# Leaf signs computed inside a factorisation, and a shorter sign chain for eigenvectors, in an eight-core graph-network kernel on Trainium2

## The chip, the cores and the metric

The kernel runs on the eight cores of one Trainium2 chip. Every core runs the same program; the 128 samples are split into 16 for each core, and the eigenvectors of the one 120x120 Laplacian are computed by every core for itself. The metric is the device time in microseconds of the slowest core.

## The reference

A layer norm with ReLU of `x` (128 samples, 120 nodes, 512 features) is followed by a graph block, and its result is added to `x`. Cut to what matters here:

```
degv = A.sum(0) + A.sum(1) - diag(A)
Ln = dinv[:, None] * (diag(degv) - A) * dinv[None, :]      # 120 x 120
_, U = eigh(Ln)                                            # all eigenvectors, with their signs
h = relu(einsum('vn,bvd->bnd', U, features) @ W1 + b1)
out = h @ W2 + b2                                          # then a non-local block on out:
g, theta, phi = maxpool2(conv(out, g_w)), conv(out, th_w), maxpool2(conv(out, ph_w))
y = softmax(theta @ phi) @ g ;  z = batchnorm(conv(y, wo_w)) + out
result = einsum('nv,bvd->bnd', U, z) + z
```

The sign of each eigenvector changes the result, so the kernel has to give each column of U the sign that the reference's eigensolver gives it.

## The kernel before

The program is written in one function, `gnn_block`, with one block of code for each engine; each engine runs its own list in order, and the engines meet at semaphores. There are three phases.

1. The matrix is built and reduced to tridiagonal form in 118 steps; beside it the leaf problem (a 15x15 corner of the tridiagonal matrix) is swept 48 times on one partition, and TensorE, ScalarE and GpSimd compute layer norm and the first product for the 16 samples.
2. The eigenvalues are bracketed by `bisect`, one eigenvalue on each of 120 partitions, and then found, with their vectors, in two rounds of `factors` (two-sided factorisation of the shifted matrix; entries along the free axis) and `twisted` (the vector and its refinement). This is work of VectorE alone, and it is a chain of small operations.
3. The signs: the *leaf chain* works out from the records of the 48 sweeps the sign that the leaf solver gives (one number, `lf[500]`), on one or 15 partitions and with seven trips over TensorE. The *eigenvector chain* works out, for each eigenvector, the sign that a divide-and-conquer solver would give it from the values of the vector at the seven cuts between leaves of 15 entries. `dgs` (sign and scale on a diagonal) and `uiT` (U plus the identity) follow, then the phase over the 16 samples, in which TensorE is the busiest.

Names. `ch` and `lc` are two counters of finished VectorE operations, each with a semaphore of its own (`s_v`, in the trace `vector_step`; and `leaf_step`): `mark` lets an operation count, `wait` holds the queue until all marked ones are done (`wait(back=1)`: all but the last), `link` is mark and wait. `TS`, `TT` and `STT` are an operation with one tensor, with two, and with two and a scalar. In `factors`, L658, L660 and L662 are the three operations of a *product step* (15 of them, on 128x32), and L666 to L672 the *scalar chain*, 26 operations of 2 or 4 elements, each linked to the one before it. L674 to L676 make `PP` and its reciprocal `rP`. In the sign section (L1079 to L1354) operations of `ch` and `lc` alternate by hand. `RW`, `PK`, `PO`, `PB`, `PC` and `lf` belong to the leaf chain, `sgn` to the eigenvector chain; `t0`, `lam` and `half` are columns of `bi`. On TensorE L1982 turns the sweeps' records, L1990 spreads the wide row of weights, L1997 sums each of four segments, L2001 and L2003 turn the results, L2008 spreads the leaf's sign, L1986 turns the vectors (`z`), L1987 spreads the largest eigenvalue (`lam`), L1993 and L2012 multiply them.

Of the kernel before, what the change touches and what calls it, by code (L numbers as in the profile page):

```python
# [95 lines left out]
def gnn_block(nc, x, adj, W1, b1, W2, b2, g_w, g_b, th_w, th_b, ph_w, ph_b, wo_w, wo_b,  # L96
              bn_gamma, bn_beta, bn_mean, bn_var, consts, out):
    _, at = shape_constants()
    with ExitStack() as ctx:
# [116 lines left out]
        sgn = sb("sgn", P, 128)  # L216
        Yt = sb("Yt", P, N)
# [44 lines left out]
        s_setv = sem("setup_on_dve")  # L262
        s_bn = sem("batch_norm_ready")
# [157 lines left out]
        def _(dve):  # L421
# [221 lines left out]
            def factors(a):  # L643
# [9 lines left out]
                for i in range(RUN):  # L653
# [22 lines left out]
                ch.link(dve.reciprocal(rP[:, :, :], PP[:, :, :]))  # L676
# [387 lines left out]
            ch.mark(TT(reach, reach, reach, ALU.mult))  # L1064
# [9 lines left out]
            ch.link(STT(out=move, in0=below_, scalar=reach, in1=move, op0=ALU.is_le, op1=ALU.mult))  # L1074
# [3 lines left out]
            al, z = ev[:, 0, 0:N], ev[:, 5, 0:N]  # L1078
# [7 lines left out]
            rows_ = RW[:, :, 0:SWEEPS]  # L1086
            fr, act_, aa = rows_[:, 0], rows_[:, 3], rows_[:, 2]
            lc.mark(dve.tensor_tensor_scan(RW[:, 4, 0:SWEEPS], fr, fr, 0.0, ALU.add, ALU.bypass))
            ch.mark(dve.tensor_reduce(sgn[:, 0:8], al.rearrange("p (c i) -> p c i", i=LEAF), AX, ALU.add))
            lc.wait()  # L1090
            lc.mark(TT(rows_[:, 4], rows_[:, 4], fr, ALU.subtract))
            ch.wait()
            ch.mark(dve.tensor_tensor_scan(sgn[:, 8:16], sgn[:, 0:8], sgn[:, 0:8], 0.0, ALU.add, ALU.bypass))
            lc.wait()
            lc.mark(TS(act_, rows_[:, 4], LEAF - 2.5, None, ALU.is_lt))
            zc = z.rearrange("p (c i) -> p c i", i=LEAF)
            ac = a.rearrange("p (c i) -> p c i", i=LEAF)
            ec = e.rearrange("p (c i) -> p c i", i=LEAF)
            eN = an.rearrange("p (c i) -> p c i", i=LEAF)
            inA, E, zA, zB, c_, aE7, dA, dB, ndef, sg7, rz, thr = (sgn[:, 16 + 7 * i:23 + 7 * i] for i in range(12))  # L1100
# [1061 lines left out]
```

## Time and profile before

| | |
|---|---|
| median of 3 runs | 727.66 us (727.51 to 728.11) |
| the profiled execution | 727.55 us |
| its span, slowest core (core 3) | 725.7 us (all cores 724.3 to 725.7) |
| VectorE busy | 650.8 us, 90% |
| TensorE busy | 399.8 us, 55% |
| ScalarE, GpSimd busy | 247.3 us, 280.1 us |
| from the start of L1079 to that of `dgs`, L1356 | 551.94 to 572.18 us |

The span runs from the first to the last instruction of a core; the execution's own time is 1.9 us more. Times in the rows are microseconds from the start of the span. A busy time is that of one operation from start to end; operations of one engine overlap, so the next can start before an operation has ended.

### The profile page before, as it was taken

What the parts mean: (1) busy time and instruction counts of PE and PEld (TensorE: products, weight loads), DVE (VectorE), ACT (ScalarE), POOL (GpSimd) and SP (SyncE); (2) the same over time, 40 slices, a digit from 0 to 9 for tenths busy, and PEclk for the clock granted to TensorE, in tenths of its full rate; (3) what the DMA queues carried; (4) which work ended last, traced back from release to release, by engine and by line L of the source; (5) the groups of instructions that cost most, each with busy time, mean ns of one, the idle gap of its engine ahead of it and who ended that gap; (6) DMA issues with size and microseconds to landing.
All of it is one profiled execution on the core that took longest, in us unless ns stands there. A gap on an engine that the chain in (4) does not pass through costs nothing.

```text
span 725.7 us, 13959 instructions; the slowest of 8 cores (724.3 to 725.7 us)
## 1 busy us (share of the span) xinstructions
PE 399.8 (55%) x2444; PEld 319.0 (44%) x2444; DVE 650.8 (90%) x4720; ACT 247.3 (34%) x965; POOL 280.1 (39%) x1166
## 2 busy tenths in 40 slices
PE   4992047776665544433323604671001299999996
PEld 3881036665555433322212503450001177787774
DVE  6788999999999999999998999999998668888883
ACT  1220013343434333333432214971000045554552
POOL 1661036666666655555555001331000024444332
PEclk9999999999999999999999999985555589999997
DMA  4000000000000000000000001330000002212121
GB/s 92 1 2 0 0 2 0 3 2 1 3 0 2 3 1 2 2 1 2 3 1 2 0 14 33 91 83 0 0 0 0 0 2 74 63 55 56 55 65 46
DMA packets 9404, 13.87 MB, mean 19 GB/s; under 512 B 2666, under 2 KB 3298, under 8 KB 9315
## 3 DMA queue, kind: packets, MB, share of 16 engines
q1 hardware_dynamic: 9315, 12.97, 6.8%
q14 instruction: 69, 0.57, 0.2%
q8 instruction: 20, 0.33, 0.2%
HBM read 9.03 MB, written 3.93 MB: 18 GB/s over the span
## 4 chain that ended last, share of the span: by engine, by line
DVE 51%; PE 23%; issue 18%; ACT 3%; DMA 2%; POOL 2%; POOLq 0%; DVEq 0%; ACTq 0%; SPq 0%
PE bank L2021 10%; DVE F L984 3%; DVE yv L951 3%; DVE bank L942 2%; DVE bank L972 2%; DVE bank L935 2%; PE bank L2086 2%; DMA xin<-in_x_dram 2%; DVE q L989 2%; DVE lf L773 2%; DVE qg L1003 2%; DVE nw L976 2%; DVE k L998 2%; DVE rv L960 1%; DVE Qs L540 1%
## 5 line engine op out<-in xcount | busy, mean ns | idle before, releaser
L1513 ACT ACTIVATE sq<-bank 119x1 f32<-119x1 f32 (+58 forms) x118 | 19.6, 166 | 255.4 <-PE bank L1888 255.4
L1896 PE MATMUL bank<-F,yv 119*119 119x2 f32 (+58 forms) x236 | 42.8, 250 | 104.0 <-DVE yv L951 102.5
L1896 PEld LDWEIGHTS bank<-F,yv 119*119 119x119 f32 (+58 forms) x236 | 32.5, 192 | 125.1 <-DVE yv L951 125.0
L1868 PE MATMUL bank<-C,F 118*118 118x118 f32 (+58 forms) x236 | 53.5, 322 | 34.4 <-DVE F L979 32.2
L1707 POOL TENSOR_TENSOR colp<-LQ,RPS 118x1 f32<-118x1 f32 (+58 forms) x117 | 21.8, 187 | 104.5 <-ACT RPS L1475 104.4
L1807 POOL TENSOR_TENSOR outL<-outA,outH 121x512 fp32r<-121x512 f32 x16 | 20.7, 1291 | 106.1 <-DVE outH L433 106.1
L1793 POOL TENSOR_TENSOR prn<-pr,rsum 128x512 f32<-128x512 f32 x32 | 33.2, 1057 | 55.9 <-DVE rsum L1423 55.9
L1868 PEld LDWEIGHTS bank<-C,F 118*118 118x118 f32 (+58 forms) x236 | 32.2, 190 | 44.5 <-DVE F L979 42.0
L1876 PE MATMUL bank<-C,F 118*118 118x118 f32 (+58 forms) x236 | 51.4, 313 | 0.0
L1892 PE MATMUL bank<-F,LQ 119*119 119x1 f32 (+58 forms) x236 | 40.5, 240 | 0.0
L1901 PE MATMUL bank<-C,cols 118*118 118x1 f32 (+58 forms) x234 | 40.2, 240 | 0.1
L1483 ACT ACTIVATE RXS<-bank,qg 118x118 f32<-118x118 f32 (+58 forms) x118 | 35.6, 301 | 11.2 <-DVE qg L1003 9.6
L1695 POOL TENSOR_TENSOR xsb<-SB,F 119x1 f32<-119x1 f32 (+58 forms) x118 | 21.8, 184 | 43.0 <-DVE SB L957 39.5
L1650 ACT ACTIVATE pr<-bank,nmax 128x256 f32<-128x256 f32 x64 | 29.6, 476 | 24.7 <-DVE nmax L1416 24.7
L1888 PE MATMUL bank<-F 119*119 119x4 f32 (+58 forms) x236 | 36.3, 223 | 2.1 <-DVE F L474 1.0
L1892 PEld LDWEIGHTS bank<-F,LQ 119*119 119x119 f32 (+58 forms) x236 | 37.2, 212 | 0.0
L1888 PEld LDWEIGHTS bank<-F 119*119 119x119 f32 (+58 forms) x236 | 34.7, 199 | 5.4 <-DVE F L474 1.3
L1475 ACT ACTIVATE RPS<-bank,F 118x118 f32<-118x118 f32 (+58 forms) x118 | 36.2, 307 | 1.7 <-PE bank L1868 1.4
L1876 PEld LDWEIGHTS bank<-C,F 118*118 118x118 f32 (+58 forms) x236 | 36.8, 210 | 0.0
L1901 PEld LDWEIGHTS bank<-C,cols 118*118 118x118 f32 (+58 forms) x234 | 36.0, 208 | 0.3
L1710 POOL TENSOR_TENSOR LQ<-LQ,RPS 117x117 f32<-117x117 f32 (+58 forms) x118 | 35.9, 304 | 0.3 <-ACT RPS L1475 0.3
L1719 POOL TENSOR_TENSOR LQ<-LQ,RXS 117x117 f32<-117x117 f32 (+58 forms) x118 | 35.7, 303 | 0.4 <-ACT RXS L1483 0.4
(596 smaller groups left out, 1724.7 us busy)
## 6 DMA issues: line engine op xcount, KB each, us to landing
xin<-in_x_dram SPq DMA_DIRECT2D x16, 240.0 KB, 2.8
xres<-in_x_dram SPq DMA_DIRECT2D x16, 240.0 KB, 3.4
out_dram<-res SPq DMA_DIRECT2D x16, 240.0 KB, 2.7
w_sb<-in_L_gnn_W_dram SPq DMA_DIRECT2D x2, 256.0 KB
C<-consts_dram SPq DMA_DIRECT2D x1, 326.0 KB, 4.0
gwb<-in_L_gnn_g_w_dram SPq DMA_DIRECT2D x1, 60.0 KB
thb<-in_L_gnn_th_w_dram SPq DMA_DIRECT2D x1, 60.0 KB
phb<-in_L_gnn_ph_w_dram SPq DMA_DIRECT2D x1, 60.0 KB
```

The costliest lines, as they stand in the source:

```text
L1475: act.activation(RPS[0:n, k % 2, 0:n], bank[0][0:n, 0:n], ACT.Copy, scale=F[0:n, 3 * k + 3:3 * k + 4]).then_inc(s_rx, 1)
L1483: act.activation(RXS[0:n, k % 2, 0:n], RX[k % 2][0:n, 0:n], ACT.Copy, scale=qg[0:n, k:k + 1]).then_inc(s_rx, 1)
L1710: pool.tensor_tensor(A1[r, r], A1[r, r], RPS[r, par, r], ALU.subtract).then_inc(s_Aq, 1)
L1719: pool.tensor_tensor(A1[r, r], A1[r, r], RXS[r, par, r], ALU.subtract).then_inc(s_A, 1)
L1793: pool.tensor_tensor(prn[:, half_, :], pr[:, half_, :], rsum[:, par, half_].unsqueeze(2).broadcast_to([P, DC // 2, HALF]), ALU.mult).then_ ...
L1868: mm(bank[0][0:n, 0:n], spread(F[0:n, 3 * k + 4:3 * k + 5], n), ident[0:n, 0:n], start=True, stop=True).then_inc(s_row, 1)
L1876: mm(RX[k % 2][0:n, 0:n], spread(F[0:n, 3 * k + 3:3 * k + 4], n), ident[0:n, 0:n], start=True, stop=True).then_inc(s_xrow, 1)
L1888: mm(bank[3][0:m, 0:4], spread(x_k, m), F[0:m, 3 * k:3 * k + 4], start=True, stop=True).then_inc(s_dx, 1)
L1892: mm(bank[7][0:m, 0:1], LQ[0:m, 0:m], x_k, start=True, stop=True).then_inc(s_ax, 1)
L1896: mm(bank[4][0:m, k:k + 129:128], spread(yv[0:m, k:k + 1], m), F[0:m, 3 * k + 2:3 * k + 4], start=True, stop=True).then_inc(s_dy, 1)
L1901: mm(bank[5][0:m, k:k + 1], spread(cols[0:m, k:k + 1] if k >= 1 else LQ[0:m, m - 1:m], m), ident[0:m, m - 1:m], start=True, stop=True).the ...
L2021: l_ = mm(to, a[p], b[q], start=start and i == 0, stop=stop and i == 2)
```

## The change

The leaf chain becomes a generator, `leaf_signs`, whose parts are issued one at a time by `beside()` from within `factors`: in both rounds after each operation of the scalar chain (26 places), in the second round also in each of the 15 product steps. What is left after the second `factors` is issued in one piece ahead of `twisted`. A bare `yield` leaves a place empty, where the chain has to wait for TensorE. Its result has a semaphore of its own, `s_ls`, and TensorE's list is put in the order in which things now come. The eigenvector chain is written anew with merged operations (both sides of a cut in one operation of 14 elements, fewer steps for the path to each cut, the sum as a dot product) and waits for named operations. `factors` adds 1e-37 to `PP` ahead of the reciprocal, in an operation of its own. Cut to its core:

```
+            def beside():
+                next(signs, None)
-            def factors(a):
+            def factors(a, beside_products):
...
                         ch.mark(TT(zs_[:, (i + 1) % 2, :, :], ZZ[:, i + 1, :, :], at_(NE, i + 1), ALU.mult))
+                    if beside_products:
+                        beside()
                     ch.wait(back=1 if i + 1 < RUN else 0)
                     ch.mark(TT(ZZ[:, i + 2, :, :], zt[:, :, :], zs_[:, i % 2, :, :], ALU.add))
...
                 for b in range(1, RUNS - 1):
-                    ch.link(TT(ry[:, 0, :, :], ends[:, :, :, b, 0], RR[:, :, b].unsqueeze(1).broadcast_to([P, 2, 2]), ALU.mult))
+                    ch.mark(TT(ry[:, 0, :, :], ends[:, :, :, b, 0], RR[:, :, b].unsqueeze(1).broadcast_to([P, 2, 2]), ALU.mult))
+                    beside()
+                    ch.wait()
...
-                ch.link(dve.reciprocal(rP[:, :, :], PP[:, :, :]))
+                ch.link(TS(rP[:, :, :], PP[:, :, :], 1e-37, None, ALU.add))
+                ch.link(dve.reciprocal(rP[:, :, :], rP[:, :, :]))
...
+            def leaf_signs():
...
+                TT(aa, act_, aa, ALU.subtract).then_inc(s_lp, 1)
+                yield
+                yield
+                yield
+                dve.wait_ge(s_lq, 1)
+                lc.mark(dve.tensor_copy(PO[0:LEAF, :, :], bank[5][0:LEAF, 0:128].rearrange("p (g s) -> p g s", g=2)[:, :, 0:SWEEPS]))
+                yield
...
+                dve.tensor_tensor(lf[:, 500:501], sgnS, fac, ALU.mult).then_inc(s_ls, 1)
+                yield
+                yield
+                yield
+                dve.wait_ge(s_tb, 2)
+                lc.mark(dve.tensor_copy(sgn[0:N, 120:121], bank[3][0:N, 0:1]))
+                yield
+            signs = leaf_signs()
...
-            factors(a)
+            factors(a, False)
...
-            factors(a)
+            factors(a, True)
+            for _ in signs:
+                pass
             twisted(N, e, an, REFINE[1], DD[:, 0, :], False)
...
+            done("gaps", TS(dAB, dAB, lam, None, ALU.subtract))
+            done("masses", dve.tensor_reduce(sgn[:, 0:8], al.rearrange("p (c i) -> p c i", i=LEAF), AX, ALU.add))
+            done("ends_A", TT(zAB[:, 0, :], ec[:, 0:7, LEAF - 1], zc[:, 0:7, LEAF - 2], ALU.mult))
+            need("gaps")
+            done("rgaps", dve.reciprocal(dAB, dAB))
...
+            done("dot", dve.tensor_tensor_reduce(sg7, sg7, reach[:, 0:7], 1.0, 0.0, ALU.mult, ALU.add, t0))
+            need("c01")
+            done("c01", TT(c01[0:N], c01[0:N], c00[0:N], ALU.mult))
+            need("c01")
+            done("t0", STT(out=t0[0:N], in0=t0[0:N], scalar=-2.0, in1=c01[0:N], op0=ALU.mult, op1=ALU.add))
+            need("t0")
+            done("t0", TS(t0[0:N], t0[0:N], 0.0, 2.0, ALU.is_ge, ALU.mult))
+            need("t0", "rz")
+            done("t0", TS(t0[0:N], t0[0:N], -1.0, rz[0:N], ALU.add, ALU.mult))
+            need("t0")
             TS(dgs[0:N, :], ident[0:N, 0:N], t0[0:N], None, ALU.mult).then_inc(s_setv, 1)
```

First place: VectorE, the last links of the scalar chain of the second `factors` and what follows. `ry`, `rr` and `RR` are the chain's, `RW` and `lf` the leaf chain's. The kernel before:

```order
L671 RECIPROCAL rr<-ry 128x2 [waits vector_step]
L672 SCALAR_TENSOR_TENSOR RR<-rr,ry 128x2 [waits vector_step]
L669 TENSOR_TENSOR ry<-ZZ,RR 128x4 [waits vector_step]
L670 TENSOR_TENSOR ry<-ry,ZZ 128x4 [waits vector_step]
L671 RECIPROCAL rr<-ry 128x2 [waits vector_step]
L672 SCALAR_TENSOR_TENSOR RR<-rr,ry 128x2 [waits vector_step]
L674 TENSOR_TENSOR PP<-ZZ,RR 128x256 [waits vector_step]
L675 SCALAR_TENSOR_TENSOR PP<-PP,ZZ 128x256 [waits vector_step]
L676 RECIPROCAL rP<-PP 128x256 [waits vector_step]
```

The kernel after, at the same place (its lines L681 to L690 are the scalar chain, L694 to L697 make `PP` and `rP`):

```order
L1226 SCALAR_TENSOR_TENSOR lf<-lf 1x15
L684 TENSOR_TENSOR ry<-ry,ZZ 128x4 [waits vector_step]
L794 ISA lf<-lf 1x15
L794 ISA lf 1x1
L687 RECIPROCAL rr<-ry 128x2 [waits vector_step]
L1231 TENSOR_REDUCE lf<-lf 1x1 [waits leaf_step]
L690 SCALAR_TENSOR_TENSOR RR<-rr,ry 128x2 [waits vector_step]
L1234 TENSOR_SCALAR lf<-lf 1x15 [waits leaf_step]
L694 TENSOR_TENSOR PP<-ZZ,RR 128x256 [waits vector_step]
L695 SCALAR_TENSOR_TENSOR PP<-PP,ZZ 128x256 [waits vector_step]
L696 TENSOR_SCALAR rP<-PP 128x256 [waits vector_step]
L697 RECIPROCAL rP<-rP 128x256 [waits vector_step]
```

Behind each link stands one leaf operation, with a wait of its own where it needs the leaf operation before it; `PP` now has one more operation between it and the reciprocal.

Second place: VectorE, the end of the second `factors` and the start of `twisted` (L721) in the kernel after; in the kernel before `twisted` follows at once.

```order
L1291 TENSOR_SCALAR lf<-lf 1x1 [waits leaf_step]
L1294 TENSOR_SCALAR lf<-lf 1x1 [waits leaf_step]
L1297 TENSOR_SCALAR lf<-lf 1x1 [waits leaf_step]
L1300 TENSOR_TENSOR lf<-RW,lf 1x1 [waits leaf_step]
L1305 COPY sgn<-bank3 120x1 [waits leaf_results_turned_and_spread]
L721 TENSOR_TENSOR ev<-ev 128x120 [waits vector_step]
L722 TENSOR_TENSOR XB<-ev,DD 128x120 [waits vector_step]
```

The first five rows are the last of the 28 instructions of the leaf chain that now stand here; the fifth waits for TensorE (L2070 in the list below). The last two are the first of `twisted`.

Third place: TensorE, from the turning of the records on. The kernel before:

```order
L1982 MATMUL bank5<-C,RS 15x48
L1986 MATMUL bank1<-C,ev 120x120 [waits setup_on_dve]
L1987 MATMUL bank7<-bi,C 128x1
L1990 MATMUL bank6<-RW,C 15x147 [waits sweeps_joined_on_dve]
L1993 MATMUL bank2<-QT,Yt 120x120 [waits vectors_turned_and_multiplied]
L1997 MATMUL bank5<-PK,C 15x1 [waits sweeps_joined_on_dve] x4
L2001 MATMUL bank3<-PK,C 1x48 [waits sweeps_joined_on_dve]
L2003 MATMUL bank3<-C,PC 1x15 x3
L2008 MATMUL bank3<-lf,C 120x1 [waits setup_on_dve]
L2012 MATMUL bank1<-dgs,UR 120x120 [waits vectors_turned_and_multiplied,setup_on_dve]
L2015 MATMUL bank5<-uiT,id1 121x120 [waits folded_weights_ready,setup_on_dve]
```

The kernel after:

```order
L2052 MATMUL bank5<-C,RS 15x48
L2055 MATMUL bank6<-RW,C 15x147 [waits sweeps_joined_on_dve]
L2059 MATMUL bank5<-PK,C 15x1 [waits sweeps_joined_on_dve] x4
L2063 MATMUL bank3<-PK,C 1x48 [waits sweeps_joined_on_dve]
L2065 MATMUL bank3<-C,PC 1x15 x3
L2070 MATMUL bank3<-lf,C 120x1 [waits leaf_sign_ready]
L2074 MATMUL bank1<-C,ev 120x120 [waits setup_on_dve]
L2075 MATMUL bank7<-bi,C 128x1
L2077 MATMUL bank2<-QT,Yt 120x120 [waits vectors_turned_and_multiplied]
L2081 MATMUL bank1<-dgs,UR 120x120 [waits vectors_turned_and_multiplied,setup_on_dve]
L2084 MATMUL bank5<-uiT,id1 121x120 [waits folded_weights_ready,setup_on_dve]
```

The products of the leaf chain now stand ahead of the turning of the vectors, `ev`, and the leaf's sign has a semaphore of its own.

## Rows read from the trace of the kernel before

**Rows 1.** The page: span, and busy time of each engine.
```profile
span 725.7 us, 13959 instructions; the slowest of 8 cores (724.3 to 725.7 us)
PE 399.8 (55%) x2444; PEld 319.0 (44%) x2444; DVE 650.8 (90%) x4720; ACT 247.3 (34%) x965; POOL 280.1 (39%) x1166
```

**Rows 2.** Windows: stretch, busy us of each engine, TensorE's clock, DMA share, GB/s.
```profile
519.14:526.41 7.27, 0.00 (x0) 0.00 (x0) 6.73 (x47) 0.00 (x0) 0.00 (x0) 0.50 0.00 1
526.41:531.57 5.16, 0.00 (x0) 0.00 (x0) 4.27 (x27) 0.00 (x0) 0.00 (x0) 0.50 0.00 0
...
552.13:572.18 20.05, 3.89 (x22) 2.34 (x22) 16.28 (x141) 0.75 (x3) 0.00 (x0) 0.50 0.00 0
572.18:725.70 153.52, 141.39 (x742) 109.82 (x742) 114.44 (x215) 70.12 (x225) 57.33 (x63) 0.92 0.18 49
```

**Rows 3.** Waits from 552 to 575 us: who waited for whom.
```profile
PE bank L2008 <- DVE lf L1341: 7.7, 1, 7.7
```

**Rows 4.** Timeline of VectorE, second scalar chain: start, busy, operation.
```profile
526.61 0.16 DVE L667 SCALAR_TENSOR_TENSOR RR<-rr,ZZ 128x2 f32<-128x2 f32 x1
526.81 0.16 DVE L669 TENSOR_TENSOR ry<-ZZ,RR 128x4 f32<-128x4 f32 x1
```

**Rows 5.** Timeline of VectorE, a product step of the second factorisation.
```profile
520.10 0.19 DVE L658 TENSOR_TENSOR zt<-ZZ,DD 128x32 f32<-128x32 f32 x1
...
520.33 0.19 DVE L662 TENSOR_TENSOR ZZ<-zt,zs_ 128x32 f32<-128x32 f32 x1
520.55 0.19 DVE L658 TENSOR_TENSOR zt<-ZZ,DD 128x32 f32<-128x32 f32 x1
```

**Rows 6.** Lines of VectorE by form, and its timeline at `PP`.
```profile
L551 DVE TENSOR_SCALAR Qs<-Qs 128x1920 f32<-128x1920 f32 x1 | 1.2, 1159 | 0.0
...
L511 DVE TENSOR_SCALAR nE<-nE 128x120 f32<-128x120 f32 x1 | 0.2, 216 | 0.0
...
531.57 0.42 DVE L674 TENSOR_TENSOR PP<-ZZ,RR 128x256 f32<-128x256 f32 x1
```

**Rows 7.** Timeline of VectorE, sign section: first and last of 42 starts.
```profile
563.92 0.16 DVE L1259 TENSOR_TENSOR lf<-lf 1x15 f32<-1x15 f32 x1
...
567.86 0.15 DVE L1322 TENSOR_TENSOR lf<-lf 1x1 f32<-1x1 f32 x1
```

**Rows 8.** Timeline of VectorE, last part of the leaf chain.
```profile
565.39 0.16 DVE L426 CUSTOM_DVE_ANT_0 junk<-lf 1x15 f32<-1x15 f32 x1
...
569.75 0.15 DVE L1341 TENSOR_TENSOR lf<-RW,lf 1x1 f32<-1x1 f32 x1
570.64 0.16 DVE L1346 COPY sgn<-bank 120x1 f32<-120x1 f32 x1 [0.75 <-PE bank L2008]
```

**Rows 9.** Timelines of VectorE and TensorE: round trips, and TensorE's last products.
```profile
553.15 0.20 DVE L1107 TENSOR_TENSOR RW<-RW 1x48 f32<-1x48 f32 x1
554.10 0.25 DVE L1110 COPY PO<-bank 15x96 f32<-15x96 f32 x1 [0.76 <-PE bank L1990]
...
556.95 0.21 DVE L1153 TENSOR_SCALAR PK<-PK 15x12 f32<-15x12 f32 x1
...
557.46 0.16 DVE L1158 RECIPROCAL PC<-bank 15x1 f32<-15x1 f32 x1 [0.19 <-PE bank L1997]
...
561.57 0.14 DVE L1221 TENSOR_SCALAR PC<-PC 15x1 f32<-15x1 f32 x1
...
562.28 0.19 DVE L1232 COPY lf<-bank 1x45 f32<-1x45 f32 x1 [0.47 <-PE bank L2003]
...
495.28 0.34 PE L1982 MATMUL bank<-C,RS 48*15 48x48 f32 x2 [2.51 <-ACT id L1610]
```

**Rows 10.** Timelines of VectorE and ScalarE: edges of the section, copy to `UR`.
```profile
551.94 0.15 DVE L1079 TENSOR_SCALAR bi<-bi 128x1 f32<-128x1 f32 x1
...
572.18 0.28 DVE L1356 TENSOR_SCALAR dgs<-C,bi 120x120 f32<-120x120 f32 x1
...
554.79 0.27 ACT L1619 ACTIVATE UR<-bank 120x120 f32<-120x120 f32 x1 [1.88 <-PE bank L1993]
```

More of the change, by code:

```diff
@@ L1046, in _ @@
+            signs = leaf_signs()
             runs_begin()
-            is_low, is_high, centre, quarter, reach, step_, middle, move, below_ = (bi[:, i:i + 1] for i in range(14, 23))
+            is_low, is_high, centre, quarter, reach_, step_, middle, move, below_ = (bi[:, i:i + 1] for i in range(14, 23))
             ch.mark(TT(is_high, is_high, is_low, ALU.subtract))
@@ L1079, in _ @@
             TS(half, t0, 0.5, None, ALU.mult).then_inc(s_setv, 1)
             dve.wait_ge(s_setv, 5)
[L1086 to L1091, printed above, removed]
@@ L1092, in _ @@
-            ch.wait()
[L1093 to L1100, printed above, removed]
@@ L1182, in _ @@
-            ch.wait()
-            ch.mark(TT(zA, zA, inA, ALU.mult))
-            lc.wait()
-            TS(Wx[:, 2 * SEG + 1:3 * SEG + 1], oW[:, part], Wx[:, 2 * SEG:2 * SEG + 1], None,
-               ALU.mult).then_inc(s_lp, 1)
-            ch.wait()
-            ch.mark(TT(zA, zA, zB, ALU.add))
-            dve.wait_ge(s_lq, 4)
-            lc.mark(dve.reciprocal(PC[0:LEAF, 4:5], bank[5][0:LEAF, 128:129]))
-            ch.wait()
-            ch.mark(absolute(zA, zA))
-            end = Wx[:, 3 * SEG:3 * SEG + 1]
@@ new lines, in _ @@
+            done("turned", TT(c_, c_, zc[:, 1:8, 0], ALU.mult))
+            need("rgaps", "ends_B")
+            done("ends", TT(zAB, zAB, dAB, ALU.mult))
+            need("mass")
+            done("inA", TS(ia[:, 0, :], sgn[:, 8:15], half, None, ALU.is_gt))
+            need("turned")
+            done("sum", TT(c_, c_, zc[:, 0:7, LEAF - 1], ALU.add))
+            need("ends")
+            done("differ", TT(chosen, zAB[:, 0, :], zAB[:, 1, :], ALU.subtract))
+            need("inA")
+            done("nA", TS(ia[:, 1, :], ia[:, 0, :], -1.0, 1.0, ALU.mult, ALU.add))
@@ new lines, in _ @@
+            need("differ")
+            done("masked", TT(chosen, chosen, ia[:, 0, :], ALU.mult))
+            done("first", TS(c00, z[:, 0:1], 0.0, 2.0, ALU.is_ge, ALU.mult))
+            need("masked")
+            done("chosen", TT(chosen, chosen, zAB[:, 1, :], ALU.add))
+            need("first")
+            done("first", TS(c00[0:N], c00[0:N], -1.0, sgn[0:N, 120:121], ALU.add, ALU.mult))
+            need("sum")
+            done("size", absolute(dAB[:, 0, :], c_))
+            need("chosen")
@@ new lines, in _ @@
+            done("larger", absolute(chosen, chosen))
+            need("larger")
+            done("larger", TT(chosen, chosen, dAB[:, 0, :], ALU.max))
+            done("sign", TS(sg7, c_, 0.0, -0.5, ALU.is_ge, ALU.add))
+            dve.wait_ge(s_setup, 2)
+            done("rz", dve.reciprocal(rz, bi[:, 7:8]))
+            need("larger")
+            done("weight", TT(chosen, chosen, aE7, ALU.mult))
+            dve.wait_ge(s_lam, 1)
+            done("thr", TS(thr, bank[7][:, 0:1], bi[:, 7:8], 8.0 * EPS * 0.5 ** 0.5, ALU.mult, ALU.mult))
@@ L1983, in _ @@
                              ident[0:SWEEPS, 0:SWEEPS])
-            z, lam = ev[0:N, 5, 0:N], bi[0:N, 5:6]
-            pe.wait_ge(s_setv, 5)
-            pe.transpose(bank[1][0:N, 0:N], z, ident[0:N, 0:N]).then_inc(s_ur, 1)
-            mm(bank[7][:, 0:1], last[0:N, :], lam, start=True, stop=True).then_inc(s_lam, 1)
             pe.wait_ge(s_lp, 1)
```

518 lines of the change are left out of this document (270 added, 248 removed).

## The prediction

> **What bounds the kernel now.** I read the page first for shares: VectorE is busy 650.8 of 725.7 us, and it is the only engine that matters between the loading phase and the per-batch phase [rows 1]. Then I cut the stretch around the change into pieces with the view of windows [rows 2]. What the reader is to see: in the scalar chain of the second factorisation (526.41 to 531.57) and in the sign section (552.13 to 572.18) TensorE is nearly or wholly idle while VectorE works or waits, and everything after 572.18, 153.5 us, is the per-batch phase, which can't begin before the eigenvectors have their signs. The waits say the same: TensorE waits 7.7 us for the one scalar `lf` that L1341 writes [rows 3]. So each microsecond taken from VectorE's queue between 488 and 572 us should move the end by a microsecond. Last I read the timeline instruction by instruction, for the pitch (start to start) of each kind of neighbour.
>
> Three pitches carry the rest:
> - A small operation that waits for the one right before it starts 0.20 us after it, though it is busy 0.16 [rows 4].
> - Neighbours that do not wait for each other start 0.10 to 0.12 us apart: a product step is zt, zs, ZZ, with ZZ 0.23 us after zt and the next zt 0.22 after ZZ, 0.45 us in all [rows 5]. In the sign section, where two independent chains already alternate, 41 successive starts take 3.94 us, 0.096 each, so a pair fits in 0.19 us [rows 7].
> - A round trip over TensorE costs 0.95 us for the wide row (L1107 to L1110), 0.51 for a segment (L1153 to L1158), and 0.71 for the last one (L1221 to L1232) [rows 9].
>
> **The sign section.** It lasts from the start of L1079 at 551.94 to that of `dgs` at 572.18 [rows 10]: 20.24 us. In it two chains share the queue: the leaf chain (`lc`, 84 operations on one or 15 partitions, the longer one, with seven trips over TensorE) and the eigenvector chain (`ch`). The change takes the leaf chain out whole, except for what does not fit in the factorisations, and the eigenvector chain is left with 37 instructions (counted in the order). Of the 37 steps from the first of them to `dgs`, six wait for the instruction right before them, at 0.20 us: 1.2 us. The other 31 have something in between; at 0.096 they take 3.0 us. I add 0.3 us for those that read a scalar per partition or reduce over 120 elements and end later than the rest (my allowance), and 0.2 us from L1079 to the first: 4.7 us. Bounds: all of them at 0.096 us, 3.8 us; all at 0.20, 7.6 us. The value lies near the low end because the rows of the same interleaved code did. The section gives back 20.24 - 4.7 = **15.5 us**.
>
> The edit costs nothing on TensorE, if cover holds: `uiT` needs `bank[2]` and the copy `UR`, which now ends at 554.79 + 0.27 = 555.06 [rows 10], 2.9 us after 552.13. Both depend on `z` alone, and in the new order they are no longer queued behind the wide row, so they come a little earlier; `dgs` comes 4.5 us after 552.13. So 1.6 us of cover is left. Were it gone, each tenth would go straight on the path.
>
> **What comes back in the tail.** The order shows 25 leaf operations (and three accumulator reads) that find no slot and run alone after the second factorisation, then the trip over TensorE, ahead of `twisted`. The same operations today run from 565.39 (the dot product) to 570.64 (the copy after L1341, which alone waits 0.89 us) [rows 8]: 5.25 us, with some eigenvector operations between them in the first half. Step by step with 0.20 for a dependent and 0.08 for an independent one I get **4.85 us**. Bounds 4.4 and 5.25.
>
> **Inside the factorisations.** (a) 47 leaf operations sit one each behind a chained operation of the two scalar chains (24 in the first, 23 in the second). A chained step leaves 0.20 us, a pair takes 0.19 to 0.22. I charge 0.02 each: 0.9 us. Bounds: nothing, and 0.10 each, 4.7 us (if the next chained step has to wait for the whole issue of the inserted one). (b) 12 sit in the product steps, ahead of ZZ, where the slot is already full: 0.10 each, 1.2 us. (c) Three accumulator reads at 0.10 and the widest operations (144 elements from PSUM, the scans): 0.5 us. (d) Round trips: the wide row's wait stands three slots behind its trigger, which is 0.6 us of 0.95, so VectorE stands 0.35 us, and the whole first chain behind it; the last segment and the turned results miss by 0.1 each; the first three segments have two product steps of 0.45 us and are covered. Together 0.6 us. Sum **3.2 us**. That TensorE is there at all when the first chain asks is shown by its last products before the gap: L1982 at 495.28 us [rows 9], and the first wait on it comes about 500.7.
>
> (e) `rP` now gets 1e-37 added before the reciprocal, in both factorisations: one more linked operation on 128x256. A two-input operation of that size takes 0.42 us, the tensor-with-constant form 0.22 at 120 elements and 1.159 at 1920 [rows 6]: 0.52 ns an element, so 0.29 at 256, and with 0.04 to the next start 0.33, twice: **0.65 us**. Upper bound 0.46 each, 0.9.
> The page "VectorE: DVE Perf Modes" of the Trainium skill (The perf-mode tier table) says that an fp32 operation with one tensor input runs at twice the rate of one with two, and the slope of 0.52 ns, half of a 0.96 GHz cycle, agrees with it; at the slower rate the term would be 0.9 us.
>
> **Sum.** -15.5 + 4.85 + 3.2 + 0.65 = -6.8 us. The profiled execution itself took 727.55 us (span 725.7 and 1.9 around it), 0.1 under the median 727.66 of the runs shown; so 720.8 us in the runs' terms.
>
> **The rivals.**
> - *The slots are cheaper and the section shorter* (chance 0.25 of a result under 719.8). Pairs hide wholly in the 0.20 us, and the section reaches the low bound: 0.9 and 0.9 less, 719.0 us. For it: 0.096 us a start held in real interleaved code [rows 7]. Against: the chained steps here are two waits on two semaphores in turn.
> - *The slots are dearer* (0.22 of a result over 721.8): the inserted operations cost about 0.08 us each, or the section stays at 6 us: 47 x 0.06 = 2.8 more, or 1.3 more, so 722.1 to 723.6 us, and 724.9 with both. For it: many are 48 elements wide and several wait for the one inserted before them, only one slot earlier. Against: rows 7 again.
> - *Slower* (0.04): an inserted operation costs the chain a whole operation. Place: the two factorisations, 59 insertions. Today's linked pitch is 0.20 us [rows 4]; if each of the 59 takes that, they cost 11.8 us, the section without any overlap takes 7.6, and the sum is -12.6 + 4.85 + 11.8 + 0.65 = +4.7: 732.3 us. It decides from (15.5 - 4.85 - 0.65) / 59 = 0.17 us each. Against it speak rows 5 and 7, where independent operations start 0.10 to 0.12 apart.
> The Trainium skill, page "VectorE: DVE Perf Modes", speaks for it in one section (The DRAIN you can't avoid): the pipe is flushed after each operation whether or not there is a wait, and one should lower the count of operations; a later section of the page (Two Vector instructions with no wait between them) has a next operation that isn't held start earlier, and this is what rows 7 show.
> - *It doesn't do what it says* (0.03): the gain is handed back in the per-batch phase, for instance since its first turn ran beside something that ended anyway. Nothing there waits for a load, TensorE's clock is at half (0.50) throughout the stretches before [rows 2], and would be again. The one thing that could move is the moment at which the clock rises in that phase, whose mean is 0.92 [rows 2]: a microsecond more at 0.50 costs at most 0.5 us, so it would have to come 12 us later to undo the gain. Then 726 to 728 us.
>
> **How the numbers follow.** The forecast (within 1.0 us of 720.8) has 0.46, the cheaper case 0.25, the dearer 0.22, slower 0.04, not passed on 0.03. The range runs from 718.4 (cheaper case with the lowest tail) to 724.0 (slots at 0.09 each), leaving 0.05 below and 0.12 above. A measurement of this kernel can tell about 0.2%, 1.5 us, from no change: faster by more than that 0.93, within 0.03, slower 0.04.
>
> **What would show it.** In the profile after: no wait on TensorE between the counterpart of L1079 and `dgs` and 4.7 us between them; the scalar chain of each factorisation 5.8 to 6.7 us long, against 5.16 in the second today [rows 2], with one wait of about 0.35 in the first; the products of the second 8.5 instead of 7.27 [rows 2]; one more operation of 0.29 us ahead of each reciprocal of 1.75; 4.9 us from the last L687 counterpart to `twisted`; the per-batch phase 153.5 us as before. The forecast is wrong if a chained pair takes 0.25 us or more, or if `dgs` or `uiT` waits for `UR` or for the largest eigenvalue.

## The result, and the profile after

The changed kernel takes 719.34 us, median of 20 runs, beside 727.76 us for the kernel before in the same session. The ratio of the two is 0.9887, 95% interval 0.9873 to 0.9901: 8.2 us, between 7.2 and 9.2, faster; the medians themselves lie 8.4 us apart. An execution in which the cores of one die run longer at a lower clock (one of the 20, at 729.69 us) is left out of the ratios. The forecast was 720.8 us in a range from 718.4 to 724.0.

The profiled execution took 719.77 us. The page of the kernel after, its span and busy times, answers to [rows 1]:

```profile
span 717.9 us, 13945 instructions; the slowest of 8 cores (714.4 to 717.9 us)
PE 399.5 (56%) x2444; PEld 319.2 (44%) x2444; DVE 646.0 (90%) x4708; ACT 246.9 (34%) x965; POOL 281.4 (39%) x1166
```

VectorE is busy 4.8 us less, though it runs only 12 instructions fewer of some 4700, and it is idle 3.0 us less. The busy time of an engine counts a moment once, however many of its operations overlap in it, and more of them overlap now. Its queue reaches `dgs` 8.3 us earlier. The windows of the kernel after answer to [rows 2]; same columns (stretch and length, busy time and count of TensorE, its weight loads, VectorE, ScalarE and GpSimd, then TensorE's clock, DMA share, GB/s):

```profile
498.47:504.30 5.83, 0.66 (x2) 0.12 (x2) 5.43 (x52) 0.00 (x0) 0.00 (x0) 0.50 0.00 0
...
520.48:528.38 7.90, 0.62 (x6) 0.36 (x6) 7.38 (x60) 0.00 (x0) 0.00 (x0) 0.50 0.00 0
528.38:533.90 5.52, 0.68 (x7) 0.30 (x7) 5.33 (x51) 0.00 (x0) 0.00 (x0) 0.50 0.00 0
533.90:542.97 9.07, 0.55 (x2) 0.47 (x2) 7.70 (x38) 0.00 (x0) 0.00 (x0) 0.50 0.00 1
...
559.60:563.88 4.28, 1.44 (x5) 1.08 (x5) 4.07 (x38) 0.74 (x3) 0.00 (x0) 0.50 0.00 2
563.88:717.90 154.02, 141.38 (x742) 110.11 (x742) 114.43 (x215) 69.94 (x225) 57.39 (x63) 0.92 0.17 49
```

The six windows are the scalar chain of the first factorisation, the products and the scalar chain of the second, the stretch from there to `twisted`, the eigenvector chain, and the per-batch phase. As a table, with the same cuts in the trace of before:

| stretch | before, us | after, us | change | forecast |
|---|---|---|---|---|
| start of `runs_begin` to the first scalar chain | 10.29 | 10.27 | -0.02 | 0 |
| first scalar chain, 26 links | 5.16 | 5.83 | +0.67 | } |
| products of the second factorisation | 7.27 | 7.90 | +0.63 | } +3.2 together |
| second scalar chain | 5.16 | 5.52 | +0.36 | } |
| operations of 1e-37, two | 0 | 0.64 | +0.64 | +0.65 |
| tail of the leaf chain | 0 | 4.84 | +4.84 | +4.85 |
| L1079 (after: L1343) to `dgs` | 20.24 | 4.47 | -15.77 | -15.5 |
| the two `twisted`, each to the start of what follows (`factors`, L1079) | 27.1 | 27.1 | 0 | 0 |

The sum of the changes is -8.65 us (-8.68 from the start of `runs_begin` to `dgs`, with less rounding). `runs_begin` starts 0.38 us later on the profiled core of after (core 6; core 3 before), so `dgs` stands 8.30 us earlier there, at 563.88 for 572.18. On the median of the eight cores it stands 8.6 us earlier, at 563.5 for 572.2.

Readings of single places in the timeline of VectorE follow. A link of the first scalar chain, which answers to [rows 4]: the next link starts 0.20 us after the last one, as before, and the leaf operation stands between them for nothing.

```profile
499.46 0.16 DVE L690 SCALAR_TENSOR_TENSOR RR<-rr,ry 128x2 f32<-128x2 f32 x1
499.54 0.16 DVE L1088 TENSOR_TENSOR sx<-T,sgn 128x7 f32<-128x7 f32 x1
499.66 0.17 DVE L681 TENSOR_TENSOR ry<-ZZ,RR 128x4 f32<-128x4 f32 x1
```

A product step of the second factorisation, which answers to [rows 5]: zt, zs, the inserted operation, ZZ, the next zt. ZZ now starts 0.35 us after zt and the next zt 0.20 after ZZ: 0.55 us for this one, whose insertion reads a scalar (0.22 us busy); the others with an insertion take 0.48 to 0.50, against 0.45.

```profile
521.97 0.19 DVE L664 TENSOR_TENSOR zt<-ZZ,DD 128x32 f32<-128x32 f32 x1
522.08 0.18 DVE L666 TENSOR_TENSOR zs_<-ZZ,NE 128x32 f32<-128x32 f32 x1
522.18 0.22 DVE L1159 TENSOR_SCALAR PK<-PK 15x12 f32<-15x12 f32 x1
522.32 0.17 DVE L670 TENSOR_TENSOR ZZ<-zt,zs_ 128x32 f32<-128x32 f32 x1
522.52 0.19 DVE L664 TENSOR_TENSOR zt<-ZZ,DD 128x32 f32<-128x32 f32 x1
```

The trip over TensorE in the first chain: L1109 triggers it at 501.07, the copy out of PSUM starts 0.95 us later, exactly as in [rows 9], and L687, which doesn't need it, is queued behind it, 0.62 us after L684 instead of 0.20.

```profile
501.07 0.20 DVE L1109 TENSOR_TENSOR RW<-RW 1x48 f32<-1x48 f32 x1
...
501.57 0.17 DVE L684 TENSOR_TENSOR ry<-ry,ZZ 128x4 f32<-128x4 f32 x1
502.02 0.24 DVE L1115 COPY PO<-bank 15x96 f32<-15x96 f32 x1 [0.28 <-PE bank L2055]
502.19 0.14 DVE L687 RECIPROCAL rr<-ry 128x2 f32<-128x2 f32 x1
```

The tail, ahead of `twisted` (L721), with the wait for the spreading of the sign. It answers to [rows 8]:

```profile
538.03 0.15 DVE L428 CUSTOM_DVE_ANT_0 junk<-lf 1x15 f32<-1x15 f32 x1
...
542.10 0.15 DVE L1300 TENSOR_TENSOR lf<-RW,lf 1x1 f32<-1x1 f32 x1
542.89 0.16 DVE L1305 COPY sgn<-bank 120x1 f32<-120x1 f32 x1 [0.65 <-PE bank L2070]
542.97 0.28 DVE L721 TENSOR_TENSOR ev<-ev 128x120 f32<-128x120 f32 x1
```

The end of the eigenvector chain, with the two edges of the section, answers to [rows 10]. Each of the last steps waits for the one before it, at 0.19 to 0.25 us; there is no wait for TensorE left in the section.

```profile
559.41 0.15 DVE L1343 TENSOR_SCALAR bi<-bi 128x1 f32<-128x1 f32 x1
...
563.63 0.21 DVE L1423 TENSOR_SCALAR bi<-bi,sx 120x1 f32<-120x1 f32 x1
563.88 0.28 DVE L1426 TENSOR_SCALAR dgs<-C,bi 120x120 f32<-120x120 f32 x1
```

The copy to `UR` on ScalarE, also in [rows 10], ends at 561.50, 2.4 us ahead of `dgs`:

```profile
561.23 0.27 ACT L1689 ACTIVATE UR<-bank 120x120 f32<-120x120 f32 x1 [0.84 <-PE bank L2077]
```

The operation of 1e-37 ahead of the reciprocal, VectorE, second factorisation: 0.29 us busy; the reciprocal starts 0.33 us after it and takes 1.75 us as before.

```profile
534.80 0.29 DVE L696 TENSOR_SCALAR rP<-PP 128x256 f32<-128x256 f32 x1
```

**The per-batch phase.** From `dgs` to the end of its span the median core needs 152.3 us in this execution, with 153.0 before; the slowest core needs 154.0, with 153.5 before. The cores' spans now lie between 714.4 and 717.9 us; before they lay between 724.3 and 725.7. That is no effect of the change that can be told: in the profiled executions of e1 to e4, f1, f2 and f3, in which the phase is the same code, the median core needs 152.2 to 153.1 us and single cores 150.8 to 154.1. In the fast runs the median core's span is 716.3 us, with 724.7 for the kernel before in the session of e1 to e4, so it fell by 8.4 us, as the time of the slowest core did. The spread goes with the moment at which TensorE's clock rises. Core 5, the fastest here, reaches the full clock just before 575 us, 11 us after its `dgs`:

```profile
570.00:575.00 5.00, 3.27 (x9) 2.25 (x9) 0.75 (x2) 0.61 (x2) 1.41 (x3) 0.56 0.00 0
575.00:577.00 2.00, 2.00 (x11) 1.54 (x12) 1.42 (x4) 1.03 (x3) 0.00 (x0) 1.00 0.00 0
```

Core 6, the slowest, reaches it at about 579 us, 15 us after its `dgs`; the other six do so between 574.8 and 576.0 us and need 152.2 to 152.4:

```profile
577.00:579.00 2.00, 2.00 (x8) 1.68 (x8) 0.98 (x3) 1.53 (x3) 0.00 (x0) 0.50 0.00 0
579.00:581.00 2.00, 2.00 (x16) 1.93 (x15) 1.45 (x3) 0.24 (x1) 0.91 (x1) 0.94 0.04 8
```

### The profile page after: what moved, and what is told of

The parts are those of the page before. It is cut to its first block, busy times and chain, and to the rows that moved or that the text cites. A ratio compares the mean times of both kernels' runs of the same rounds, so it can differ in the third digit from the quotient of the medians.

```text
span 717.9 us, 13945 instructions; the slowest of 8 cores (714.4 to 717.9 us)
## 1 busy us (share of the span) xinstructions
PE 399.5 (56%) x2444; PEld 319.2 (44%) x2444; DVE 646.0 (90%) x4708; ACT 246.9 (34%) x965; POOL 281.4 (39%) x1166
## 4 chain that ended last, share of the span: by engine, by line
DVE 52%; PE 23%; issue 18%; ACT 3%; DMA 2%; POOL 2%; POOLq 0%; DVEq 0%; ACTq 0%; SPq 0%
PE bank L2090 10%; DVE F L1005 3%; DVE yv L972 3%; DVE bank L963 2%; DVE bank L993 2%; DVE bank L956 2%; PE bank L2155 2%; DVE q L1010 2%; DVE lf L794 2%; DMA xin<-in_x_dram 2%; DVE nw L997 2%; DVE qg L1024 2%; DVE k L1019 2%; DVE rv L981 1%; DVE Qs L542 1%
```

## The experiments

Ten kernels ran, 4 to 12 runs each, beside the kernel before (727.53 us, 727.79 and 727.69 in the three sessions: e1 to e4, f1 to f4, g1 and g2); ratios are to it. The edits are shown against the changed kernel. Where a kernel is compared with the changed one, that is across sessions, at 719.34 us, and a difference under some 2 us is then hard to tell by the runs alone.

### e1: the old eigenvector chain, with the leaf chain moved

```
-            done("gaps", TS(dAB, dAB, lam, None, ALU.subtract))
...
-            done("t0", TS(t0[0:N], t0[0:N], -1.0, rz[0:N], ALU.add, ALU.mult))
+            ch.mark(dve.tensor_reduce(sgn[:, 0:8], al.rearrange("p (c i) -> p c i", i=LEAF), AX, ALU.add))
...
+            ch.link(TT(t0[0:N], t0[0:N], rz[0:N, 0:1], ALU.mult))
```

> The changed kernel with the eigenvector chain as it was before, whole and now without the leaf chain beside it; the leaf chain stays inside the factorisations. The changed kernel has 719.34 us. Theory (once the leaf chain is gone, the eigenvector chain alone is on the path, so its rewriting is worth its own length): about 44 dependent steps of 0.19 us and 18 free ones of 0.08 make 9.8 us instead of the 4.5 measured in the changed kernel, so +5.3 us, 724.6 us. Rival (the gain is the moving of the leaf chain, the rewriting is worth nothing measurable): 719 to 720 us.

Measured: 724.53 us, ratio 0.9956 (0.9941 to 0.9971), 5.2 us above the changed kernel. The edges of the section, VectorE's timeline of e1: 10.08 us instead of 4.47.

```profile
558.82 0.15 DVE L1343 TENSOR_SCALAR bi<-bi 128x1 f32<-128x1 f32 x1
...
568.90 0.28 DVE L1452 TENSOR_SCALAR dgs<-C,bi 120x120 f32<-120x120 f32 x1
```

The rewriting is worth 5.6 us in the section and 5.2 in the runs. The rival is out.

### e2: the new eigenvector chain, with the leaf chain left where it was

```
             def beside():
-                next(signs, None)
+                return
...
                 ch.mark(ins)
                 in_half[name] = ch.n
+                for _ in range(2):
+                    next(signs, None)
...
             need("r15")
             done("dot", dve.tensor_tensor_reduce(sg7, sg7, reach[:, 0:7], 1.0, 0.0, ALU.mult, ALU.add, t0))
             need("c01")
+            for _ in signs:
+                pass
```

TensorE's list is in the order of before in it, and `rP` is made as before.

> The kernel before with the new eigenvector chain alone: the leaf chain stays in the sign section, two of its operations issued behind each operation of the new chain, and rP without the added 1e-37 as before. Before has 727.76 us. Theory (the leaf chain with its seven trips over TensorE sets the length of the section, so a shorter chain beside it gains little): the section goes from 20.2 to 19.2 us, 726.7 us. Rival (VectorE's count of operations sets it): 20 operations fewer at 0.096 us, 725.8 us or lower.

Measured: 727.39 us, ratio 1.0004 (0.9979 to 1.0029): no change that can be told. The section, VectorE's timeline of e2:

```profile
552.27 0.15 DVE L1340 TENSOR_SCALAR bi<-bi 128x1 f32<-128x1 f32 x1
...
570.97 0.16 DVE L1304 COPY sgn<-bank 120x1 f32<-120x1 f32 x1 [0.65 <-PE bank L2081]
...
572.24 0.28 DVE L1431 TENSOR_SCALAR dgs<-C,bi 120x120 f32<-120x120 f32 x1
```

It takes 19.97 us, 0.27 less than before, of which 18.7 pass until the leaf's sign is back from TensorE at 570.97. The leaf chain alone set the length; the new chain, 5.6 us shorter by itself, was covered by it nearly whole. The count of operations didn't set it: VectorE has 129 in the section for 142 and it takes as long.

Together e1 and e2 show that the parts do not add: the new chain alone gives nothing, moving alone gives 3.0 us (less what the two operations of 1e-37 cost), both give 8.4.

### e3: the leaf chain moved, but with no operation inside the factorisations

```
             def beside():
-                next(signs, None)
+                return
```

> The changed kernel with no leaf operation inside the factorisations: the whole leaf chain runs alone ahead of the last twisted. Theory (59 inserted operations cost 1.66 us in the slots, by the changed kernel's trace, and would take some 10 us plus six exposed trips over TensorE alone): +11 us, 730.4 us, and the chains back at 5.16 and 7.27 us. Rival (the slots were not free, the gain came from the merged operations alone): less than +6 us, under 725.5 us.

Measured: 729.57 us, ratio 1.0025 (1.0012 to 1.0038), 10.2 us above the changed kernel. VectorE's timeline of e3, the first leaf operation, the first wait for TensorE and the last:

```profile
535.85 0.17 DVE L1076 COPY sgn<-T 128x7 f32<-128x7 f32 x1
...
538.42 0.25 DVE L1115 COPY PO<-bank 15x96 f32<-15x96 f32 x1 [0.76 <-PE bank L2055]
...
553.31 0.16 DVE L1305 COPY sgn<-bank 120x1 f32<-120x1 f32 x1 [0.65 <-PE bank L2070]
```

The 84 leaf operations take 17.5 us alone, with seven waits for TensorE of which the trace shows 0.76, four times 0.30, 0.56 and 0.65 us. The scalar chains are back at 5.16 and 5.15 us, the products at 7.28. In the changed kernel the same operations cost 1.66 us in the slots and 4.84 in the tail: 6.5 us. The slots are worth 11.0 us by these traces; `dgs` comes 10.8 us later on the median core, and the runs say 10.2.

### e4: 1e-37 folded into the addition that makes PP

```
-                ch.link(STT(out=PP[:, :, :], in0=PP[:, :, :], scalar=0.0, in1=ZZ[:, 1:RUN + 2, :, 1], op0=ALU.add, op1=ALU.add))
-                ch.link(TS(rP[:, :, :], PP[:, :, :], 1e-37, None, ALU.add))
-                ch.link(dve.reciprocal(rP[:, :, :], rP[:, :, :]))
+                ch.link(STT(out=PP[:, :, :], in0=PP[:, :, :], scalar=1e-37, in1=ZZ[:, 1:RUN + 2, :, 1], op0=ALU.add, op1=ALU.add))
+                ch.link(dve.reciprocal(rP[:, :, :], PP[:, :, :]))
```

> The changed kernel with 1e-37 given as the constant of the addition that makes PP, where 0.0 stood, and the operation that added it to rP gone. Theory (two linked operations of 0.29 us busy, 0.33 to the next start): -0.65 us, 718.7 us. Rival (the reciprocal starts when it did, since something else holds it): no change, 719.3 us.

Measured: 718.63 us, ratio 0.9880 (0.9853 to 0.9907), 0.7 us under the changed kernel. The stretch from `PP` to the second operation of `twisted` (so it is measured from here on) shrank by 0.34 us in the first factorisation and 0.31 in the second. The runs alone could not tell 0.7 us from nothing (the interval is 3.9 us wide); the trace can.

### f1: a second operation in each link

```
+            def extra():
+                ex.mark(TT(sx2[:, 4 + ex.n:5 + ex.n], sx2[:, 1:2], sx2[:, 2:3], ALU.mult))
...
                     beside()
+                    extra()
                     ch.wait()
```

> The changed kernel with one more operation in each of the 52 places of the two scalar chains: a product of 128x1 on columns of its own, waited for by nobody, behind the leaf operation. The changed kernel has 719.34 us. Theory (a link leaves 0.20 us, of which the leaf operation takes about 0.09; a second one fits only in part, so a place grows from 0.20 to about 0.25): 0.05 x 52 = +2.6 us, 721.9 us. Rival (each further operation costs its whole pitch of 0.09): +4.7 us, 724 us. Rival (there is still room for two): no change.

Measured: 720.72 us, ratio 0.9910 (0.9897 to 0.9923), 1.4 us above the changed kernel; the chains take 6.66 and 6.18 us for 5.83 and 5.52, which is 0.03 us for each of 52 operations. The timeline of VectorE in f1, a link, the leaf operation, the further one (L656), the next link:

```profile
530.34 0.14 DVE L692 TENSOR_TENSOR ry<-ZZ,RR 128x4 f32<-128x4 f32 x1
530.42 0.13 DVE L1193 COPY PC<-PK 15x1 f32<-15x1 f32 x1
530.48 0.14 DVE L656 TENSOR_TENSOR sx<-sx 128x1 f32<-128x1 f32 x1
530.55 0.15 DVE L696 TENSOR_TENSOR ry<-ry,ZZ 128x4 f32<-128x4 f32 x1
```

Three starts in 0.21 us: 0.08, 0.06, 0.07. Operations of one element follow each other faster than the 0.09 I had charged, and the estimate of 0.05 was too high too. A slot holds two for these 0.03 us.

### f2: the products of the first factorisation used too

```
-            factors(a, False)
+            factors(a, True)
```

> The changed kernel with the product steps of the first factorisation used too (15 places more). Theory (an operation costs 0.05 us in a product step and 0.20 in the tail): the tail ahead of the last twisted shrinks from 4.85 to about 2.4 us, the products of the first factorisation grow by 0.7, three more trips over TensorE stand in a scalar chain and cost 0.1 each: -1.4 us, 717.9 us. Rival (TensorE, busy with the samples until 495 us, isn't there when the earlier waits come): a stall in the first factorisation, 719 us or more.

Measured: 716.95 us, ratio 0.9854 (0.9842 to 0.9867), 2.4 us under the changed kernel, a microsecond more than expected. The tail shrank by 2.43 us (`PP` to `twisted` 6.94 for 9.37), the stretch to the first chain grew by 0.75, and the two scalar chains, in which I had expected 0.3 us more of waiting, fell from 5.83 to 5.60 and from 5.52 to 5.33. TensorE was there in time; the rival is out.

### f3: no tail

```
+                def link_(ins):
+                    ch.mark(ins)
+                    if room:
+                        beside()
+                    ch.wait()
...
-                ch.link(TT(gam, dn, up, ALU.add))
+                link_(TT(gam, dn, up, ALU.add))
...
+            room.append(1)
             twisted(N, e, an, REFINE[0], DD[:, 0, :], False)
+            room.clear()
```

with `factors(a, True)` as in f2, 1e-37 as in e4, and `link_` in place of each `ch.link` of `twisted`.

> As f2_both_products, and leaf operations also behind each linked operation of the first twisted (120 elements, 0.28 us busy, 0.32 from one to the next), so that nothing is left for the tail; 1e-37 given as the constant of the addition as in e4_guard_folded. Theory: tail -4.85, products of the first factorisation +0.7, trips +0.3, the places in twisted +0.4, the guard -0.65: -4.1 us, 715.2 us. Rival (an operation of 120 elements leaves no room, each insertion costs 0.1 and the two copies of TensorE's results stall): 717 us.

Measured: 714.66 us, ratio 0.9820 (0.9808 to 0.9833), 4.7 us under the changed kernel. VectorE's timeline of f3, two links of the first `twisted` with a leaf operation between them, and the copy of the leaf's sign, which now stands before `PP`:

```profile
510.04 0.28 DVE L728 TENSOR_TENSOR ev<-ev 128x120 f32<-128x120 f32 x1
510.24 0.14 DVE L1182 TENSOR_TENSOR PK<-PK,PC 15x1 f32<-15x1 f32 x1
510.36 0.28 DVE L729 TENSOR_TENSOR XB<-ev,DD 128x120 f32<-128x120 f32 x1
...
534.04 0.16 DVE L1312 COPY sgn<-bank 120x1 f32<-120x1 f32 x1 [0.16 <-PE bank L2079]
```

The link of 120 elements takes 0.32 us as before, and the first `twisted` 10.34 us from its second operation to the next factorisation, as without insertions: it took them for nothing, where I had charged 0.4. The stretch from `PP` to `twisted` is 4.25 us, the 4.24 of before.

### f4, g1 and g2: the clock at the start of the per-batch phase

```
+            for _ in range(22):
+                mm(bank[0][:, :], ident[:, :], w2_sb[:, :], start=True, stop=True)
             z, lam = ev[0:N, 5, 0:N], bi[0:N, 5:6]
             pe.wait_ge(s_setv, 5)
...
+            for _ in range(4):
+                mm(bank[0][:, :], ident[:, :], w2_sb[:, :], start=True, stop=True)
             pe.wait_ge(s_setv, 6)
```

In g1 the counts are 16 and 2, in the changed kernel; in g2 21 and 2, in f3. Each product is two passes of TensorE.

> The changed kernel with 22 products of 512 columns into bank 0, read by nobody, on TensorE while it would wait for the eigenvectors, and 4 more while it would wait for their signs. Theory (at the start of the per-batch phase TensorE runs at 0.50 for 11 to 15 us since it stood idle before, and the waits for it there, 0.59, 0.55, 1.73 and 4.66 us, halve when the clock is up): -3 to -4 us, about 716 us, and less spread between the cores. Rival (the clock doesn't rise for these products, or falls again before 564 us): no gain, or up to 3 us slower if they run into the turning of the vectors.

Measured: 721.23 us, ratio 0.9914 (0.9901 to 0.9926), 1.9 us above the changed kernel. I had sized the products wrongly: the timeline of TensorE in f4 shows 44 passes that end at 563.9, where the vectors, ready at 559.1, should have been turned.

```profile
542.37 2.08 PE L2073 MATMUL bank<-w_sb,C 128*128 128x512 f32 x2
563.79 0.27 PE L2077 MATMUL bank<-C,ev 120*120 120x120 f32 x1
```

But the clock did rise, at about 547 us, and the phase took 150.3 us on the median core from the product with `dgs` to the end, with 151.9 in the changed kernel. The clock did not stay up through the start of the phase, though. It held over the first products (from 568.2 us on, on the profiled core) and fell to 0.50 again between 573 and 576 us on every core; on the profiled one TensorE had stood idle for 2.9 us just before, waiting for GpSimd. It was back at 1.00 between 576 and 582 us. A window of f4, with the columns of [rows 2]:

```profile
575.00:577.00 2.00, 2.00 (x6) 1.30 (x4) 0.08 (x1) 0.39 (x2) 0.00 (x0) 0.50 0.00 0
```

> As f4_warm_clock with 16 and 2 products instead of 22 and 4. In f4 each product took 0.84 us at the full clock, and 22 ran 4.8 us into the turning of the vectors and 4 another 2 us into the signs, while the per-batch phase itself, from the product with the signed diagonal to the end, shrank by 1.6 us on the median core. Theory (the warm clock is worth that 1.6 us once the products end in time): 717.7 us. Rival (the gain of f4's phase came from its late start, as other work was done by then; or the clock falls in the gap before the phase): 719.3 us.

Measured: 718.23 us, ratio 0.9873 (0.9857 to 0.9890), 1.1 us under the changed kernel, where 1.6 was expected. The products now end in time (the 32 passes at 558.2 us on the profiled core, where the vectors are turned at 559.5), and `dgs` comes when it did. The other part of the rival is what the trace shows: the clock falls soon after the phase begins, on five cores at 565 to 566 us, some 2 us after the product with `dgs`, and on three (0, 3 and 5) only at 570 to 571. Two cores of g1 in the same window, core 2 and core 3:

```profile
568.00:570.00 2.00, 0.04 (x1) 0.00 (x0) 1.12 (x2) 0.00 (x0) 0.69 (x1) 0.50 0.00 0
568.00:570.00 2.00, 0.00 (x0) 0.00 (x0) 0.43 (x2) 0.00 (x0) 1.45 (x3) 1.00 0.00 0
```

The three cores whose clock held longer need 150.2 to 150.4 us from that product to the end, the other five 151.7 to 152.2. They start the phase together, so the late start of f4 isn't needed to explain its shorter phase. On the median core g1 gains only 0.2 us in the phase, 151.7 for 151.9; on the slowest, which sets the time, it gains 1.5, 152.2 for 153.7.

> f3_no_tail with 21 products behind the spreading of the leaf's sign and 2 behind the product of the vectors. f3 has 714.66 us. Theory (both gains add up, since they lie in different stretches): -1.6 us, 713.1 us. Rival (as for g1): 714.7 us.

Measured: 713.50 us, ratio 0.9805 (0.9790 to 0.9819), 1.2 us under f3. This is the fastest of all: 14.2 us under the kernel before, 5.8 under the changed one. The second difference agrees with the first, but both are across sessions and the intervals of the ratios overlap, so that the runs alone do not show the gain. The clock falls in g2 as well, between 560 and 563 us by core, and is back between 569 and 573. Of the 3 to 4 us that I had read off the waits at the start of the phase a third came at most: the products lift the clock ahead of the phase but do not hold it in the phase. Products in the gaps of its start were not tried.

## Why the forecast held, and the term that was off

**VectorE's queue sets the end.** Right: -8.6 us at `dgs` on the median core, -8.4 in the runs.

**The sign section, -15.5 us.** Right: -15.77. That the leaf chain had set its length, and that the eigenvector chain alone is what remains, is shown from both sides by e1 (10.08 us with the old chain alone) and e2 (19.97 with the new chain under the leaf chain). Counting the 37 steps, six at 0.20 us and the others at the pitch of the interleaved code, was right too: in the trace six take 1.27 us and the other 31 take 3.01. With 0.2 us up to the first of them this is 4.47; the allowance of 0.3 us for operations that end later was not needed. The cover of `uiT` was larger than I said, 2.4 us instead of 1.6, since TensorE's product of the vectors no longer stands behind the wide row.

**The tail, +4.85 us.** Right: 4.84, since [rows 8] held the same operations. The 4.9 us that were named from the last L687 counterpart (now L708) to `twisted` hold from its end; from its start it is 5.21.

**The operations of 1e-37, +0.65 us.** Right: 0.64 in the trace, 0.65 and 0.7 by e4's trace and runs.

**Inside the factorisations, +3.2 us.** This term was sized wrongly, by a factor of two: 1.66 us. Its parts: (b) the 12 operations in product steps cost 0.63 us, 0.05 each, and not 0.10. An operation on one to 15 partitions and few elements starts 0.10 us after zs, ZZ only 0.07 to 0.14 after it, and the wait that ZZ had already had (0.12 after zs) is used up by it. (a), (c) and (d), 2.0 us together, were 1.03. In the first chain 24 of 26 links take 0.205 us on average, the link with the trip 0.62 and the one with the 144 elements from PSUM 0.28. The trips were sized about right: 0.42 us in the first chain, where I charged 0.35, and 0.08 and 0.14 in the second, where I charged 0.1 twice. That leaves some 0.4 us for the links (0.02 each charged, 0.9 in all) and for scans and accumulator reads (0.5 charged). So the second chain, 5.52 us, lies below the 5.8 to 6.7 that were named. f1 tells why: a link leaves room for two small operations, so that one wide or late one delays little. TensorE was free in time, as I had read from its list, though the first wait on it came at 502.0 us and not at about 500.7.

**The cheaper case and the dearer.** The time fell in the range of the cheaper case, 719.3 us against the 719.0 worked out for it, and not within 1.0 us of the forecast's 720.8. In part this is luck. That pairs hide almost wholly in a link came. That the section would reach 3.8 us did not, it took 4.47; the product steps at half their price, which that case didn't have, made up for it. The dearer case is out: 47 operations in the chains cost 1.03 us together with their trips, 0.02 each and not 0.08, and the section is far from 6 us. The low end of the range, 718.4 us, was meant as the cheaper case with the lowest tail; that sum gives 718.6.

**Slower, if an inserted operation costs a whole operation.** Out: e3 gives 11.0 us for the slots, and f1 0.03 us for one more operation. The page "VectorE: DVE Perf Modes" of the Trainium skill says (The DRAIN you can't avoid) that a flush after each operation can't be avoided by leaving out semaphores and (Rules for kernel authors) that one should minimise the count of operations. For operations of one to 15 elements the measurement differs: unwaited neighbours start 0.06 to 0.12 us apart while each is busy 0.13 to 0.20, and it is the wait for the last result, 0.20 us, that costs.

**The phase after it as before.** Right, as far as can be told: the differences, 0.7 us less on the median core and 0.5 more on the slowest [rows 2], lie within what the same phase takes in the other kernels, and the median over the runs moved as the time did. The moment at which TensorE's clock rises in it, which was named as the one thing that could move, does move from core to core, by 5 us here. (At 0.5 us for each microsecond it would take 13.6 us to hand back 6.8, not the 12 that I wrote.) The cores of g1 show that the clock is worth 1 to 2 us there; why one core of eight gets the full clock 3 to 5 us later than the others stays open.

The term inside the factorisations, 1.54 us, and the sign section, 0.27, make up the difference between -6.8 and the -8.65 of the trace; the runs, at -8.4 and known within 1 us, agree with it.

## What to carry to other kernels

A chain of dependent small operations left, in each step of 0.20 us, room for one operation or two of another chain, and a second chain that depends on nothing in the first could be threaded through it nearly for nothing; look for such a chain not beside another that ends later, but wherever its inputs are ready. Of two chains that share a stretch, shortening the shorter gave nothing (e2) until the longer was gone (e1), so price the parts in the order in which they bind. And once slots prove free, use them all: the tail that the change left was the largest item still on the path, and taking it into the unused slots (f3, with the constant folded) gave more than half of the change's own gain again.

## What the runs showed of the hardware that was not expected

In the first factorisation, before and after, GpSimd turns to `w2L` and `fwL` while VectorE multiplies. The timeline of GpSimd in the kernel after:

```profile
493.83 1.28 POOL L1851 TENSOR_TENSOR w2L<-w_sb,w2H 128x512 fp32r<-128x512 f32 x1 [5.97 <-ACT id L1680]
495.08 0.72 POOL L1852 TENSOR_TENSOR fwL<-fw,fwH 121x256 fp32r<-121x256 f32 x1
```

and of VectorE at the same moment:

```profile
493.92 1.24 DVE L670 TENSOR_TENSOR ZZ<-zt,zs_ 128x32 f32<-128x32 f32 x1
495.19 0.65 DVE L664 TENSOR_TENSOR zt<-ZZ,DD 128x32 f32<-128x32 f32 x1
```

An operation that is busy 0.19 us elsewhere takes 1.24, and the next 0.65: each ends within 0.05 us of GpSimd's. It costs some 1.5 us wherever it falls; on cores 1, 3 and 5 one part of it fell on the first leaf operation, a copy with one input, and in e4 both fell in the first scalar chain, which was 7.26 us long on that core, with the stretch ahead of it 1.6 us shorter. The page "SBUF — State Buffer" of the Trainium skill (Who interferes with whom) calls a shared pair of ports an exclusive lock, and says that a VectorE instruction with two inputs in SBUF contends with a GpSimd instruction that reads SBUF. The trace agrees for the operations shown, which have two inputs each. It is in both kernels alike and has no part in the result; moving GpSimd's two operations was not tried.
